# Phase 3 of a six-layer decoder kernel: down product without the fp32r split, relu moved to ScalarE, biases moved to TensorE and ScalarE, schedule table rewritten

**Profiler page.** How to read it: one execution, slowest core, us unless ns; L and a number is a source line. 1 busy time by engine, 2 the same in 40 slices (tenths; PEclk the granted TensorE clock), 3 DMA queues, 4 the chain that set the end, 5 groups by cost and what they waited for, 6 DMA issues and landing times. The chain is left out here.

```text
span 4138.5 us, 59033 instructions
## 1 busy us (share of the span) xinstructions
PE 3415.8 (83%) x19630; PEld 2589.5 (63%) x19630; DVE 2920.1 (71%) x8450; ACT 1999.0 (48%) x3687; POOL 1285.3 (31%) x1713
## 2 busy tenths in 40 slices
PE   3888898888888845799999999999998756888886
PEld 2566666666666534567777777777776535666664
DVE  5578787777787743566666666766665436999996
ACT  3455555555555522244444444444444334666564
POOL 1134333343333431122222222222222102444443
PEclk8899999899999967999999999999999767999998
DMA  7444434444344112244444444444443320000000
GB/s 180 73 83 74 79 70 95 78 79 76 69 98 74 26 36 65 59 74 84 83 83 83 83 83 83 85 85 84 83 86 69 70 74 1 27 25 31 21 26 16
DMA packets 207788, 284.55 MB, mean 69 GB/s; under 512 B 50880, under 2 KB 136128, under 8 KB 198784
## 3 DMA queue, kind: packets, MB, share of 16 engines
q1 hardware_dynamic: 207488, 280.78, 34.1%
HBM read 179.75 MB, written 96.73 MB: 67 GB/s over the span
## 5 line engine op out<-in xcount | busy, mean ns | idle before, releaser
L1308 DVE CUSTOM_DVE_ANT_0 ps<-ps,future 128x512 f32<-128x512 f32 (+3 forms) x2048 | 958.0, 513 | 337.1 <-PE ps L942 330.0
L1629 ACT ACTIVATE pt<-ps 128x512 f32<-128x512 f32 x1280 | 720.3, 597 | 512.8 <-PE ps L963 499.8
L963 PE MATMUL ps<-q_stack,k_stack 97*128 97x512 f32 (+3 forms) x2048 | 566.5, 356 | 211.0 <-DMA q_stack<-nmaxT 179.0
L1812 POOL TENSOR_SCALAR_AFFINE_SELECT pt<-pt 128x256 f32<-128x256 f32 x1024 | 401.1, 429 | 738.0 <-ACT pt L1629 737.6
L942 PE MATMUL ps<-k_stack,q_stack 96*128 96x512 f32 (+3 forms) x2048 | 543.5, 350 | 52.8 <-DVE nmax L1308 33.6
L963 PEld LDWEIGHTS ps<-q_stack,k_stack 97*128 97x128 f32 x2048 | 367.4, 200 | 349.0 <-DMA q_stack<-nmaxT 212.2
L942 PEld LDWEIGHTS ps<-k_stack,q_stack 96*128 96x128 f32 x2048 | 378.1, 205 | 130.2 <-issue 44.2
L1834 POOL TENSOR_TENSOR hid<-hid,gate_of 128x512 f32<-128x512 f32 x128 | 164.3, 1283 | 690.7 <-DVE hid L1448 690.7
L977 PE MATMUL ps<-pt,v_ones 128*32 128x512 f32 (+3 forms) x4096 | 335.1, 472 | 31.9 <-POOL pt L1812 31.8
L816 PE MATMUL ps<-eh,w_hi 128*128 128x512 f32 (+1 forms) x672 | 281.5, 419 | 13.9 <-DVE xl L1289 11.4
L1308 DVE DVE_READ_ACCUMULATOR2_ANT nmax<- 128x1 f32 x2048 | 285.7, 139 | 0.3
(11 more groups left out here) (272 smaller groups left out, 8122.7 us busy)
## 6 DMA issues: line engine op xcount, KB each, us to landing
qk_scratch<-parts SPq DMA_DIRECT2D x64, 1024.0 KB, 5.8
q_stack<-qk_scratch SPq DMA_DIRECT2D x384, 128.0 KB, 5.0
k_stack<-qk_scratch SPq DMA_DIRECT2D x384, 128.0 KB, 5.7
gate_of<-gate_scratch SPq DMA_DIRECT2D x128, 256.0 KB, 5.0
x_mid<-x_ring SPq DMA_DIRECT2D x32, 512.0 KB, 2.6
x_ring<-x_mid SPq DMA_DIRECT2D x32, 512.0 KB, 5.1
w_stage<-in_w SPq DMA_DIRECT2D x17, 512.0 KB, 10.4
x_ring<-in_x SPq DMA_DIRECT2D x16, 512.0 KB, 4.6
```

Of the source, the lines that this page charges most:

```text
L963: done = e.matmul(bank(bank_of[piece])[:, at:at + SEQ - j * P], a.k[0:97, base + h, j * P:(j + 1) * P], a.q[0:97, base + h, j * P:SEQ], st ...
L1308: done = e.tensor_tensor_reduce(src, src, future[:, SEQ - width:SEQ], -1.0, 3e38, ALU.add, ALU.min, nmax[:, g % 2, u // 5 * 2 + h, t:t + 1])
L1629: e.activation(dst, src, ACT.Exp).then_inc(exp_up.sem)
L1812: done = e.affine_select(out=blk, in_=blk, compare_op=ALU.is_ge, fill=0.0, base=0, pattern=[[0, 2], [1, P]], channel_multiplier=-1)
```

**Old kernel.**

| what | before |
|---|---|
| median of three runs | 4129.87 us |
| profiled execution, its time / its span | 4140.3 us / 4138.5 us |
| busy over the span: PE, DVE, ACT, POOL | 83%, 71%, 48%, 31% |
| phase 3: period of one batch, from the chain (line 1475 at 3605.68 and at 3646.34 us) | 40.66 us |
| DVE busy in 3560 to 3660 / 3660 to 3760 us | 96.20 / 95.39 us of 100 |
| line 1499 on DVE (128x512): mean over 3620 to 4030 us / the one at 3803.99 us | 892 ns / 0.69 us |
| line 1475 on DVE (128x256): mean over 3620 to 4030 us / its neighbours of the same size | 1034 ns / 0.42 us |
| ACT_TABLE_LOAD (exp and sine), two for each batch | 1283 ns each |

**Reference program.**

```python
# x: [16, 512, 256] fp32; six sublayers, each x = layernorm(x + f(x))
x = _layernorm(x + _L0_attn_ref(...))      # phase 1
x = _layernorm(x + _L0_xattn_ref(...))     # phase 1
x = _layernorm(x + _L0_ffn_ref(...))       # phase 2, ten experts
x = _layernorm(x + _L1_attn_ref(...))      # phase 2
x = _layernorm(x + _L1_xattn_ref(x, ctx, mask, ...))   # phase 3: one head of 256 channels, 64 keys, bias bo
x = _layernorm(x + _L1_ffn_ref(x, ...))                # phase 3, below

def _L1_ffn_ref(x, W1, b1, theta, w_real, w_imag, W2, b2):     # W1 256x1024, W2 1024x256
    hidden = x @ W1 + b1
    imag = w_imag * sin(theta + hidden * 0.1)
    q = hidden + (cos(theta) * w_real + sin(theta) * w_imag) * imag * 0.1
    return relu(q) @ W2 + b2
```

**Modification.**

`W2` is no longer put through the high and low split: it is loaded once as fp32 into `w_down`, and `fd` is one unsplit fp32 matmul for each of two output halves. VectorE's add-bias-and-relu (line 1508) goes; ScalarE's copy to `act_h` becomes a relu with the bias, into fp32 `act`; GpSimd's `act_l` goes. The bias of the cross-attention output becomes a one-row matmul (`ones` x `co_b`) at the end of the `cw` product, the bias of the down product joins the copy out of banks 6 and 7, and both `tb` pieces of phase 3 go. The table of phase 3 has new numbers for every piece.

```diff
-    dict(xqT=CT * 256, xk=CT * 256, xv=CT * 256, xo=CT * 256, w1=CT * FF, w2=FT * DIM),
+    dict(xqT=CT * 256, xk=CT * 256, xv=CT * 256, xo=CT * 256, w1=CT * FF),
...
-    3: (33.17, {
+    3: (31.45, {
         "tensor": {
...
-            "fa": [26.12, 34.23, 36.52, 37.93, 41.9, 49, 51.78, 56.5],
-            "fd": [39.35, 44.64, 50.41, 53.2, 57.92, 60.86, 62.23, 66.03],
-            "bk 3": [68.82],
+            "fa": [37.798, 43.482, 44.899, 47.658, 51.853, 56.099, 58.583, 62.384],
+            "fd": [50.668, 53.858, 57, 60.143, 63.285, 66.771, 70.792, 72.518],
+            "bk 3": [77.556],
...
-        put("tb", "x1", b)
...
-        put("tb", "ff", b)
...
-        co_b, f2_b = sb(st3, "co_b_rows", [P, DIM]), sb(st3, "f2_b_rows", [P, DIM])
+        co_b, f2_b = sb(st3, "co_b_row", [1, DIM]), sb(st3, "f2_b_cols", [P, CT])
+        ones = sb(st3, "ones", [1, P])
+        wf2 = sb(st3, "w_down", [P, FT, DIM])
...
-        act_h, act_l = sb(st3, "act_h", [P, DEEP, SEQ], F32R), sb(st3, "act_l", [P, DEEP, SEQ], F32R)
+        act = sb(st3, "act", [P, DEEP, SEQ])
...
+                    ops.append((ones[:, :], co_b[:, :]))
                     product(e, bank(bank_of[piece])[:, 0:DIM], ops).then_inc(cw_up.sem)
...
-                    e.wait_ge(*fc_lo[key])
+                    e.wait_ge(*fc_up[key])
...
-                        cols = slice(c * P, (c + 1) * P)
-                        done = product(e, bank(6 + c), three(wf2[0][:, i, cols], wf2[1][:, i, cols],
-                                                             act_h[:, i % DEEP, :], act_l[:, i % DEEP, :]),
-                                       start=i == 0, stop=i == FT - 1)
+                        done = e.matmul(bank(6 + c), wf2[:, i, c * P:(c + 1) * P], act[:, i % DEEP, :], start=i == 0,
+                                        stop=i == FT - 1)
...
-                    e.wait_ge(*fb_add[key])
-                    e.tensor_scalar(ang[:, k, :], ang[:, k, :], b1_c[:, i:i + 1], 0.0, ALU.add, ALU.max).then_inc(fb_up.sem)
...
-                        e.activation(back[:, c, :], bank(6 + c), ACT.Copy).then_inc(bk_copy.sem)
+                        if ph == 2:
+                            done = e.activation(back[:, c, :], bank(6 + c), ACT.Copy)
+                        else:
+                            done = e.activation(back[:, c, :], bank(6 + c), ACT.Identity, bias=f2_b[:, c:c + 1])
+                        done.then_inc(bk_copy.sem)
...
-                    e.wait_ge(*fb_up[key])
-                    e.activation(act_h[:, k, :], ang[:, k, :], ACT.Copy).then_inc(fc_hi.sem)
+                    e.wait_ge(*fb_add[key])
+                    e.activation(act[:, k, :], ang[:, k, :], ACT.Relu, bias=b1_c[:, i:i + 1]).then_inc(fc_up.sem)
...
-                elif kind == "fc":
-                    k = key[1] % DEEP
-                    e.wait_ge(*fc_hi[key])
-                    e.tensor_tensor(act_l[:, k, :], ang[:, k, :], act_h[:, k, :].bitcast(F32),
-                                    ALU.subtract).then_inc(fc_lo.sem)
...
+                        e.dma_start(wf2[:, :, :], dram["w3"][:, W3.cols:].rearrange("p (a b) -> p a b", a=FT)).then_inc(
+                            down_in, 16)
```

More of the change, by code:

```diff
@@ L291 @@
     }),
-    3: (33.17, {
+    3: (31.45, {
         "tensor": {
[L294 to L299, removed]
-            "fa": [26.12, 34.23, 36.52, 37.93, 41.9, 49, 51.78, 56.5],
-            "fd": [39.35, 44.64, 50.41, 53.2, 57.92, 60.86, 62.23, 66.03],
-            "bk 3": [68.82],
+            "cw": [-44.295],
+            "tc x1": [-28.819],
+            "cs": [-23.855],
+            "cp": [-16.754],
+            "tm co": [-13.994],
+            "tc ff": [5.095],
+            "fa": [37.798, 43.482, 44.899, 47.658, 51.853, 56.099, 58.583, 62.384],
+            "fd": [50.668, 53.858, 57, 60.143, 63.285, 66.771, 70.792, 72.518],
+            "bk 3": [77.556],
         },
         "scalar": {
[11 rows of a table removed]
[11 rows of a table added]
         },
         "vector": {
[L318 to L328, removed]
+            "cw": [-25.512],
+            "tc x1": [-26.708],
+            "cs": [-22.844],
+            "ce": [-19.626],
+            "ln x1": [-8.494],
+            "lm x1": [-3.618],
+            "tc ff": [6.465],
+            "fa": [42.369, 46.746, 51.655, 52.843, 58.377, 60.868, 64.073, 65.147],
+            "fb": [44.842, 50.483, 53.402, 57.204, 59.916, 62.847, 65.705, 66.465],
+            "ln ff": [78.615],
+            "lm ff": [83.491],
         },
         "gpsimd": {
[L331 to L335, removed]
+            "ln x1": [-4.648],
+            "ln ff": [82.365],
         },
         "sync": {
-            "ld 3": [-48.92],
-            "st 3": [78.97],
+            "ld 3": [-34.372],
+            "st 3": [85.767],
         },
@@ L547, in decoder @@
                                   (("fa_up", "tensor"), ("fa_ang", "scalar"), ("fa_turn", "vector")))
-        fb_sin, fb_add, fb_up = (signal(n, e, "fb") for n, e in
-                                 (("fb_sin", "scalar"), ("fb_add", "vector"), ("fb_up", "vector")))
-        fc_hi, fc_lo = signal("fc_hi", "scalar", "fc"), signal("fc_lo", "gpsimd", "fc")
+        fb_sin, fb_add = signal("fb_sin", "scalar", "fb"), signal("fb_add", "vector", "fb")
+        fc_up = signal("fc_up", "scalar", "fc")
         fd_up = signal("fd_up", "tensor", "fd")
@@ L765, in decoder @@
         w3q, w3k, w3v, w3o = (W3.get(n, CT) for n in ("xqT", "xk", "xv", "xo"))
-        wf1, wf2 = W3.get("w1", CT), W3.get("w2", FT)
+        wf1 = W3.get("w1", CT)
         phase_c, real_c, imag_c, b1_c = (ff_c[:, i * FT:(i + 1) * FT] for i in range(4))
@@ L808, in decoder @@
                    "ff": ("bk", 3)}
-        LN_BIAS = {"x0": xo_b, "a1": proj_b, "x1": co_b, "ff": f2_b}
+        LN_BIAS = {"x0": xo_b, "a1": proj_b}
         def three(lh, ll, rh, rl):
@@ L838, in decoder @@
             "keys_up", "keys_tile", "keys_hi", "keys_lo", "bq_up", "bq_parts", "circle_up", "sin_up"))
-        ctx_in3, ctx_parts3, mask_in3, ff_in3 = (mark(n) for n in ("ctx_in3", "ctx_parts3", "mask_in3", "ff_in3"))
+        ctx_in3, ctx_parts3, mask_in3, ff_in3, down_in = (mark(n) for n in (
+            "ctx_in3", "ctx_parts3", "mask_in3", "ff_in3", "down_in"))
         chunks, n = {}, 0
@@ L1748, in scalar @@
                     if before[0] >= 0:
-                        e.wait_ge(*fc_lo[before])
+                        e.wait_ge(*fc_up[before])
                     e.wait_ge(*fa_up[key])
@@ L1788, in gpsimd @@
                     e.wait_ge(consts.sem, KM_READY + 2)
+                elif kind == "prologue":
+                    e.memset(ones[:, :], 1.0)
                 if kind in ("prologue", "end"):
@@ L1866, in sync @@
                             e.dma_start(dst[:, :], dram[name]).then_inc(mask_in3, 16)
-                        for dst, name in ((co_b, "co_b"), (f2_b, "f2_b")):
-                            e.dma_start(dst[:, :], dram[name].partition_broadcast(P)).then_inc(mask_in3, 16)
+                        e.dma_start(co_b[:, :], dram["co_b"].partition_broadcast(1)).then_inc(mask_in3, 16)
+                        e.dma_start(f2_b[:, :], dram["f2_b"]).then_inc(mask_in3, 16)
+                        e.dma_start(wf2[:, :, :], dram["w3"][:, W3.cols:].rearrange("p (a b) -> p a b", a=FT)).then_inc(
+                            down_in, 16)
                         e.dma_start(ff_c[:, :], dram["ff_c"]).then_inc(ff_in3, 16)
@@ L1898, in sync @@
                         e.wait_ge(small_in, 112)
+                    else:
+                        e.wait_ge(down_in, 16)
                 if kind == "end":
@@ L2037, in lay_out @@
         out[name] = cols_of(a["L1_xattn_" + key])
-    out["co_b"], out["f2_b"] = a["L1_xattn_bo"], ff["b2"]
+    out["co_b"], out["f2_b"] = a["L1_xattn_bo"], cols_of(ff["b2"])
     out["ff_c"] = np.concatenate([cols_of(a["L1_ffn_quantum_phases"]), cols_of(a["L1_ffn_quantum_weights_real"]),
```

**After the run.** Run time went down by 3.1%.

The changed kernel takes 4001.6 us, the median of 3993.08, 4001.62 and 4007.16 us, against 4130.2 us before: a ratio of 0.9686, with a 95% interval of 0.9663 to 0.9709, or about 129 us less. One further execution took 7980.11 us, about twice as long, with a granted clock of 1.0 in its record; it is left out as disturbed.

A forecast was written before the change was run, and what follows sets the result against it. VectorE bounds phase 3 before, TensorE after: the period falls from 40.7 to near 34.2 us, 6.5 us less for 16 batches, 104 us, giving 4026 us. The range was 3970 to 4065 us.

The forecast's parts named there:

- VectorE sets the pace before, TensorE after: Phase 3: VectorE, busy 95%, limits a 40.7 us batch before; TensorE becomes the limit after, at about 33.3 us.
- VectorE's load: Phase 3: VectorE's work falls from 38.6 to about 26 us a batch, 6.1 us of it from the bias-and-relu pass.
- the held time: VectorE passes held by long GpSimd instructions give back 3.4 us (line 1497), 1.6 (line 1499), about 1.5 (near line 1475).
- TensorE's cost: Down product: 16 unsplit matmuls at 0.86 us, 13.7 us a batch, replace 48 split ones at 0.23 us, 11.0 us.
- rival in which a matmul with full-width weights costs 1.5 us: Down product: weights not hidden, TensorE about 44 us a batch, kernel about 4190 us; strongest opposing case, slower overall given 0.02.
- The rival with 0.43 us for a matmul: Attention heads run one after another; ScalarE and waits hold the period near 30 us, about 3960 us; held less likely.
- The bias row of the cross-attention output: One-row matmul in phase 3, forecast to add 0.4 us a batch to TensorE.
- the last one of the sum: Phase 3 period: from about 33.3 us of TensorE work to near 34.2 us, with gaps and a granted clock under 1.
- The allowance of 0.9 us a batch for gaps and clock: Phase 3: the margin between about 33.3 us of TensorE work and the forecast period near 34.2 us.
- Preparation: Before phase 3's batches: loses the split of two weight chunks but waits for the same bytes; forecast no gain.

**Why the prediction was right.**

It gave 4026 us with a range of 3970 to 4065 us; 4001.6 us was measured.

**The main cause is that VectorE, which was busy 95% of phase 3 with 39 us of work a batch, fell to 26.8 us, and that TensorE, freed by this and given a matching order, then ran without a gap: the period of a batch went from 40.93 to 33.01 us, 127 us over 16 batches.** The prediction had named this: VectorE sets the pace before, TensorE after. It held. Two things in it were missing or off, the order of the work and the size of the gaps; both stand below.

**VectorE's load.** It forecast a fall to about 26 us: 6.1 us from the bias-and-relu pass that moves to ScalarE, the rest because GpSimd's long passes hold VectorE. 26.8 us was measured, and both parts were shown. With GpSimd's `act_l` pass alone taken out, VectorE's unchanged rounding pass fell from 858 to 422 ns on average and the kernel took 4048.1 us in place of 4139.1. In the trace of the kernel before, 23 of 58 rounding passes begin while GpSimd forms `act_l` and take 1.04 to 1.52 us; the other 35, of which 7 begin in its last 0.06 us, take at most 0.43. With a GpSimd pass whose result no one uses put into the changed kernel, the period rose from 33.0 to 35.3 us, and each of the 27 VectorE passes of 0.69 us that began inside it took 1.41. Not shown is how much of the saved time comes this way: taking `act_l` out also spares TensorE a wait of about 2.5 us a batch for it, and the added pass also delays GpSimd's own step of the layer norm, for which VectorE waits 0.90 us.

The Trainium skill treats this in SBUF — State Buffer, section Who interferes with whom: a VectorE instruction with two SBUF inputs contends with a GpSimd instruction that reads SBUF, and so does one in a two-port mode, which a `tensor_scalar` can enter; there, whoever issues first has the shared ports for its whole instruction and the other blocks fully. The trace agrees. Of the passes with both tensors in SBUF, all 9 of 58 that began inside a GpSimd pass over a whole tile went from 0.69 to 1.65 us or more. The rounding pass and the relu pass, each a `tensor_scalar` with its tensor in SBUF, were held as well (0.43 to as much as 1.52 us, 0.49 to as much as 1.90). The pass with one tensor in PSUM took 0.74 us all 7 times that it began inside one, with 1.8 us or more of it still to run.

**The two parts don't add.** The sum took the relu pass and the held time as separate terms. With the relu pass alone taken out the kernel took 4052.2 us, 87 us less than before; with GpSimd's pass alone, 4048.1 us, 91 us less; with all the work of the change but the old order, 4035.4 us, 104 us less.

**TensorE's cost.** The prediction took an unsplit matmul as two records of 0.43 us, read from attention's products in phase 2. That was right. In the changed kernel a pair of unsplit matmuls shows as the four records of the first row, from 3874.34 us; split matmuls follow each other every 0.23 us, so the one whose successor starts at 3876.29 has its own place from 3876.06. That leaves 1.72 us for the pair, 0.86 each:

```profile
3874.34 1.88 PE L1158 MATMUL ps<-act,w_down 128*128 128x512 f32 x4
3875.66 0.80 PE L812 MATMUL ps<-yh,w_hi 128*128 128x512 f32 x1
3876.29 0.40 PE L812 MATMUL ps<-yh,w_lo 128*128 128x512 f32 x1
```

The Trainium skill, FP8 and Floating Point Precision, section TensorE Precision Notes, says that true FP32 takes four passes through the array. The trace is near that: 0.86 against 0.23 us is 3.7 times. The prediction's rival in which a matmul with full-width weights costs 1.5 us fell: the weight loads of 189 ns do not lengthen the 0.43 us from record to record. The rival with 0.43 us for a matmul fell too. The bias row of the cross-attention output, put at 0.4 us, took 0.71: split matmuls of 256 columns follow each other every 0.12 us, so the row's place runs from 3870.42 to 3871.13.

```profile
3870.30 0.28 PE L812 MATMUL ps<-w_lo,v_h 128*128 128x256 f32 x1
3870.51 0.69 PE L812 MATMUL ps<-co_b_row,ones 1*128 1x256 f32 x2
3871.13 1.98 PE L1158 MATMUL ps<-act,w_down 128*128 128x512 f32 x4
```

**The size that was off.** The step that missed is the last one of the sum: "with gaps and a granted clock under 1" the period was put at 34.2 us, from 33.3 us of TensorE work (its own terms, 30 - 11.0 + 13.7 + 0.4, give 33.1). There were no gaps and the clock was 1.00 in the steady stretches, so the period was 33.01 us; 1.2 us for 16 batches are 19 of the 24 us by which the point was too high. Before the change the granted clock in phase 3 was 0.93 to 0.97, while TensorE was busy 80 to 83% of the time.

**What the prediction didn't see** is how much hung on the order. It has no term for the new schedule table. Measured, the old order keeps the changed kernel at 36.05 us a batch and 4035.4 us; the new order on the kernel before makes it slower, 4158.6 against 4139.3 us. The allowance of 0.9 us a batch for gaps and clock lies between what the two orders leave on the same work, about nothing with the new one and 3.0 us with the old. That the point came out so near is in part luck.

**Preparation** was given nothing, and from the last store of phase 2 to the first angle on ScalarE it took 114.0 us before (3361.0 to 3474.99) and 111.2 after (3351.0 to 3462.17).

**What to carry to other kernels.**

Compare the mean of a VectorE pass with its shortest occurrence. Where the mean is far above, look at what GpSimd runs at that moment: a GpSimd pass that no one waits for can still hold VectorE for most of its own length, and taking it away speeds code that nobody touched. An unsplit fp32 matmul costs TensorE more than three fp32r ones (0.86 against 0.69 us here), and still pays where another engine makes the split and sets the pace; with that engine relieved, the price shows: split matmuls in the changed kernel make a batch 1.15 us shorter. When loads change, lay the order out again and judge both together: here the new order was worth 3.0 us a batch on the lighter work and cost 2.2 us on the old.

**What the runs showed of the hardware that was not expected.**

The held time depends on when the passes meet and not on how many there are: with the eight GpSimd passes left in place and only the relu pass taken from VectorE, the mean of the rounding pass fell from 858 to 505 ns.

What is held can be tiny. The layer norm has a VectorE instruction over 128x4 elements with both inputs in SBUF. In the kernel before, from 3560 to 3860 us, it takes 0.15 us 7 times and 1.22 to 1.23 us the 8 times that it begins while GpSimd forms `act_l`. Not every GpSimd instruction holds VectorE as long as it shows in the trace: 15 rounding passes began during GpSimd's own 128x4 step of the layer norm, which shows as 1.13 us, and all took 0.42 us.

The added GpSimd pass put about 3 us on VectorE, which was 20% idle, and still 2.3 us on the period. I read this as later work in a fixed order waiting behind the pass that was held, or behind GpSimd's delayed step of the layer norm; no run separates these.
